# Adjacency attention over 16 graphs: stores of graphs 0 to 13 moved from ScalarE to SyncE

**Profiler page.** The page is one execution under the profiler, slowest core; times in us unless marked ns, Lnnn a source line. Parts: engine busy times, 40 slices in busy tenths (PEclk is TensorE's granted clock), DMA queues, the critical chain, the costliest instruction groups (busy, mean ns, idle before and its releaser), DMA issues.

```text
span 323.2 us, 7477 instructions
## 1 busy us (share of the span) xinstructions
PE 313.8 (97%) x2270; PEld 309.2 (96%) x2270; DVE 255.6 (79%) x636; ACT 253.7 (79%) x558; POOL 219.5 (68%) x314
## 2 busy tenths in 40 slices
PE   8989999999999999999999999999999999999992
PEld 8868999999999999999999999999999999989991
DVE  3796956978878697887969788786988878796875
ACT  3556858988888898888979888897988888586753
POOL 1766668598696969879697986869688682702113
PEclk9999999999999999999999999999999999999998
DMA  7825152261734517174450726237061733613013
GB/s 238 349 83 171 42 195 101 85 226 49 261 99 149 210 42 253 67 245 112 168 186 11 269 80 253 104 135 221 25 260 73 258 102 155 179 70 122 3 66 130
DMA packets 13773, 47.25 MB, mean 146 GB/s; under 512 B 1839, under 2 KB 3637, under 8 KB 11701
## 3 DMA queue, kind: packets, MB, share of 16 engines
q1 hardware_dynamic: 11029, 38.84, 35.4%
q10 hardware_dynamic: 2720, 8.13, 6.4%
HBM read 38.54 MB, written 8.42 MB: 145 GB/s over the span
## 4 chain that ended last, share of the span: by engine, by line
PE 87%; DVE 5%; DMA 2%; ACT 2%; issue 2%; POOL 1%; POOLq 0%; DVEq 0%; ACTq 0%
PE ps_a L598 10%; PE ps_a L599 10%; PE ps_a L597 10%; PE ps_u L680 9%; PE ps_u L684 8%; PE ps_u L682 8%; PE ps_u L698 8%; PE ps_u L696 8%; PE ps_u L697 8%; DVE alpha L1226 2%; DMA si_wide<-si_row 2%; PE ps_a L707 2%; PE ps_a L567 1%; PE ps_a L569 1%; PE ps_a L568 1%
## 5 line engine op out<-in xcount | busy, mean ns | idle before, releaser
L680 PE MATMUL ps_u<-g_hi,al_hi 128*128 128x258 f32 x240 | 68.2, 284 | 1.8 <-DVE al_lo L1237 1.4
L697 PE MATMUL ps_u<-v_lo,al_hi 128*128 128x256 f32 x240 | 67.7, 282 | 0.0
L684 PE MATMUL ps_u<-g_hi,al_lo 128*128 128x258 f32 x240 | 67.6, 282 | 0.0
L698 PE MATMUL ps_u<-v_hi,al_lo 128*128 128x256 f32 x240 | 67.6, 282 | 0.0
L682 PE MATMUL ps_u<-g_lo,al_hi 128*128 128x256 f32 x240 | 67.5, 281 | 0.0
L696 PE MATMUL ps_u<-v_hi,al_hi 128*128 128x256 f32 x240 | 67.5, 281 | 0.0
L680 PEld LDWEIGHTS ps_u<-g_hi,al_hi 128*128 128x128 f32 x240 | 45.2, 188 | 2.7 <-issue 1.8
L682 PEld LDWEIGHTS ps_u<-g_lo,al_hi 128*128 128x128 f32 x240 | 45.5, 190 | 0.0
L684 PEld LDWEIGHTS ps_u<-g_hi,al_lo 128*128 128x128 f32 x240 | 45.5, 189 | 0.0
L698 PEld LDWEIGHTS ps_u<-v_hi,al_lo 128*128 128x128 f32 x240 | 45.4, 189 | 0.0
L696 PEld LDWEIGHTS ps_u<-v_hi,al_hi 128*128 128x128 f32 x240 | 45.2, 188 | 0.1
(11 more groups left out here) (187 smaller groups left out, 911.0 us busy)
## 6 DMA issues: line engine op xcount, KB each, us to landing
adj_in<-adjT_dram SPq DMA_DIRECT2D x16, 1024.0 KB, 6.2
x_in<-x_dram SPq DMA_DIRECT2D x15, 512.0 KB, 4.8
xT_raw<-xT_dram SPq DMA_DIRECT2D x14, 512.0 KB, 3.4
out_dram<-res ACTq DMA_DIRECT2D x14, 512.0 KB, 4.9
si_wide<-si_row SPq DMA_DIRECT2D x15, 256.0 KB, 4.0
w_raw<-Wk_dram SPq DMA_DIRECT2D x2, 256.0 KB, 3.5
s_raw<-xT_dram SPq DMA_DIRECT2D x1, 512.0 KB, 5.2
xT_raw<-x_dram SPq DMA_DIRECT2D x1, 512.0 KB, 6.8
```

Of the source, the lines that this page charges most:

```text
L680: nc.tensor.matmul(bank[:, 0:U1], al_hi[u][:, j, cols], g2_hi[u][:, j, :], start=j == 0, stop=False)
L684: end = nc.tensor.matmul(bank[:, 0:U1], al_lo[u][:, j, cols], g2_hi[u][:, j, :], start=False, stop=j == NB - 1)
L697: nc.tensor.matmul(bank, al_hi[u][:, j, cols], v_lo[:, j, :], start=False, stop=False)
L698: end = nc.tensor.matmul(bank, al_lo[u][:, j, cols], v_hi[:, j, :], start=False, stop=j == NB - 1)
```

**Timings so far.**

| | before |
|---|---|
| median of 3 runs | 324.48 us (324.44 to 325.8) |
| the profiled execution | 325.13 us, span 323.2 us |
| granted TensorE clock, mean | 0.996 |
| PE busy | 313.8 us (97%) |
| DVE, ACT, POOL busy | 79%, 79%, 68% |
| chain that ended last | PE 87%, DVE 5%, DMA 2%, ACT 2%, issue 2% |
| queue q1 (SyncE) | 38.84 MB, 35.4% of 16 engines |
| queue q10 (ScalarE) | 8.13 MB, 6.4% |
| stores of res by ScalarE | x14, 512 KB each, 4.9 us to landing |

**Reference program.**

```python
Xw = X @ Wv + bv
sj = Xw @ aw[:d, 0]
si = Xw @ aw[d:, 0]
e = leaky_relu(sj[:, None, :] + si[:, :, None] + ab[0], negative_slope=0.2)
alpha = A * exp(e)
T = alpha / (sum(alpha, -1, keepdims=True) + 1e-12)
H, Xk = 0, X
for k in range(3):
    H = H + Xk @ Wk[k] + bk[k]
    Xk = T @ Xk
out = layernorm(X + relu(H))
```

**Change tried.** The stores of graphs 0 to 13 leave ScalarE's program. SyncE issues them, in each step between the load of the adjacency and the scores' way through DRAM, with the same wait for the four blocks of res. Behind the loop, the store of graph 12 stands ahead of the load of the last x and of the scores of graph 15, and the store of graph 13 behind the last load into x_in.

```diff
+            def store(q, g4, u):
+                sp.wait_ge(res_ready, done(g4, 4))
+                sp.dma_start(out_of[q, u], res_t[:, :, :].rearrange("p b d -> p (b d)")).then_inc(stored, 16)
+
-            def step(q1, q3, q4, g4, u, xT_next=True):
+            def step(q0, q1, q3, q4, g4, u, xT_next=True, stores=True):
                 if xT_next:
                     load_xT(q4, g4 + 16, u)
                 load_adj(q3, g4 + 12, 1 - u)
+                if stores:
+                    store(q0, g4 - 4, 1 - u)
                 spread_si(g4 + 8)
                 load_x(q1, g4 + 4, 1 - u)
...
             for g in range(LOOP_TO, G - 3):
                 single(g, xT_next=g + 4 < G)
+            store(LAST // PAR - 1, LAST4 - 12, 0)
             sp.wait_ge(x_split, done(LAST4, 4))
             sp.dma_start(xT_raw[:, :, :].rearrange("p k n -> p (k n)"), x_of[LAST // PAR, 1]).then_inc(last_x_loaded, 16)
             spread_si(LAST4)
             load_x(LAST // PAR, LAST4 - 4, 0)
+            store(LAST // PAR - 1, LAST4 - 8, 1)
...
-            def store(q, g4, u):
-                act.wait_ge(res_ready, done(g4, 4))
-                act.dma_start(out_of[q, u], res_t[:, :, :].rearrange("p b d -> p (b d)")).then_inc(stored, 16)
-
-            def finish(q, g4, u):
+            def finish(g4):
                 for b in range(NB):
                     normalise(g4, b)
-                store(q, g4, u)
...
                 normalise(g4 - 4, 2)
                 normalise(g4 - 4, 3)
                 g2_high(g4 + 8, u, 1)
-                store(q, g4 - 4, 1 - u)
                 leave_c21(g4 + 8, u, 1)
...
-            finish(LAST // PAR - 1, TWO - 4, 0)
+            finish(TWO - 4)
...
-            finish(LAST // PAR - 1, TWO, 1)
+            finish(TWO)
```

**Estimate beforehand.** The prediction took TensorE as the limit through the loop (busy 97% of the span, chain of waits 87% PE). Its terms, -0.2 + 1 + 5.4 = about +6 us, gave 330.7 us, range 327.3 to 335.5.

**Outcome.** Change in run time: +1.5%.

| | before | changed |
|---|---|---|
| median | 324.72 us (324.44 to 325.8, 4 runs) | 331.05 us (329.19 to 332.21, 4 runs) |
| ratio to before | | 1.0153, 95% interval 1.0109 to 1.0197 |
| span of the profiled execution | 323.2 us | 328.7 us (its time 330.48 us) |
| PE busy | 313.8 us | 316.3 us |
| granted clock, mean | 0.996 | 0.987 |

A forecast was written before the change was run, and what follows sets the result against it.

The forecast's parts named there:

- PE stops in the tail: Tail: late exponentials of graph 15 (298.5, +7.7 us) hold up graph 14's work; PE stops, end moves 5 to 5.5 us.
- The slack: Tail: the next V matmuls start at 299.64 with about 2.5 us to spare before late scores stop PE.
- A lower clock after PE's gap: Tail, behind PE's gap: a lower clock could add some time; no size given.
- Loop stores in one queue with the scores: Loop: the scores row may come up to 1 us later behind the store; 1 us put on all the loop.
- ScalarE's freed issue slots: Loop: taking the 0.34 us store issue from ScalarE gains about nothing, 0 to 0.3 us in all.
- -0.2 + 1 + 5.4: Whole kernel: ScalarE's freed issue -0.2, loop stores +1, tail +5.4, together about +6 us.

**Why the time came out in the range, and which steps of the prediction missed.**

The cause. One of the 14 moved stores made the kernel slower. In the tail SyncE waited for the normalised graph 12 and put its 512 KB store, and the 512 KB load of the last x, ahead of the 2 KB row with the scores of graph 15. The row was written at 290.08 instead of 286.05, its load followed after 3.49 us instead of 1.66 us, and the exponentials of graph 15 ran at 297.21 instead of 290.82. PE stood still for 3.64 us behind them, and the matmuls after this gap took 2.60 us longer, 2.1 us of it at half the clock. With only this store moved, in the kernel before, the time rose from 325.88 to 330.35 us, beside 330.81 us for the whole change; with all 14 stores on SyncE but this one behind the scores it was 325.03 us against 324.98.

**PE stops in the tail, because the exponentials of graph 15 precede the work of graph 14 on two engines: right, with the size off.** The prediction put the exponentials at 298.5 (+7.7 us) and the stall at 5 to 5.5 us. They ran at 297.21 (+6.4 us), and PE stood still for 3.64 us. The row's time behind the megabyte was estimated too long, some 3 us more than before where it was 1.8 us more (3.49 against 1.66), and the write was issued at 290.08, not near 290.9: the load was put near 295.5 and started at 293.57. The slack was put too low: PE's next product came 2.9 us later than before (301.01 against 298.08) on exponentials 6.4 us later, so 3.5 us were taken up and not 2.5. The wait named by the trace is also one product earlier than the one forecast: PE did not stop at the second products of graph 14 but at the weights' product of block 3 of graph 15, which needs the PSUM bank of block 1; that bank was emptied late, because ScalarE's copy out of it stood behind the late exponentials and VectorE's (g_lo) ran behind its first late work on alpha.

**A lower clock after PE's gap "could add some": a term that was left without a number, and it was 1.1 to 2.1 us.** PE idled from 297.4 to 301.0, the granted clock in the stretches fell from 1.0 to 0.5 (2.4 to 1.2 GHz) and stayed there to about 306.6; the matmuls from 301.01 to the first product into ps_b took 8.32 us instead of 5.72 us. With 28 matmuls on a constant tile in the gap the clock stayed at 1.0, the same stretch took 6.25 us (the 0.53 us over 5.72 is a late v_lo), and the time was 328.46 us instead of 331.05. So the clock made 2.1 us there, and 1.1 us in a second trace of the changed kernel, whose stretch took 7.35 us. The Trainium skill, TensorE: Matmul & The Clock Gate, section Part 1: The HAM clock gate, says that "the default state is throttled, and activity releases the throttle". The filled gap agrees: the same late inputs, no idleness, no fall of the clock.

**Loop stores in one queue with the scores: +1 us, wrong; no cost was measured.** The prediction feared that the row would come up to 1 us later behind the store. Over the 12 steps with a store, the load of the scores followed their write after 2.18 us in the mean, against 2.23 us with the store in ScalarE's queue, and the write ran 0.17 us earlier than before at the start of the loop and at its end. Only in the last loop step did the row come later behind the store in every trace, by 0.2 to 0.45 us (1.83 to 2.06 us in the five traces with the stores on SyncE, 1.61 us in the three without), and PE did not wait for it. The Trainium skill, DMA: Bandwidth & Descriptors, section Issuing engines are not separate DMA queues, says that transfers started by different engines run on the same 16 DMA engines and interleave, and that a second issuing engine only saves the time to issue. The loop agrees with it: 2.23 us with two queues, 2.18 us with one. In the tail a megabyte is issued just before the row, and with that megabyte behind the row the load followed after 1.59 us instead of 3.49. That the queue plays no part there too is argued from the loop, as no run issued the megabyte from ScalarE; which of its two transfers delays the row more was not tried either.

**ScalarE's freed issue slots gain about nothing: right.** With the stores on SyncE and the tail's order repaired the ratio was 1.0004 (0.9987 to 1.0021). PE was busy 40.00 of 40 us from 100 to 140 both before and after.

**A small gain was missed.** The last x is no longer loaded just behind the scores of graph 14. The exponentials that need these scores ran at 281.65 (their load issued at 277.49) instead of 282.35 (issued at 277.21), PE's wait of 0.4 us for VectorE's y (the sum that is normalised) vanished, and the tail ran 0.71 us ahead of before until the gap. Of this 0.18 us was there already at the product ahead of that wait (288.72 against 288.90).

So the sum forecast, -0.2 + 1 + 5.4 = about +6 us, and the measured one, -0.7 + 3.6 + 2.6 = +5.5 us of span, agree by luck, through errors that offset each other: the stall and the loop were put too high by 1.5 to 2 and 1 us, the stretch behind the gap was put at nothing where it was 2.6 (2.1 of it the clock's), and the early tail was left out.

The wait and the traffic are not equal partners. With the wait for graph 12 kept and the megabyte issued behind the scores, the time was 325.4 us, ratio 1.0033 (1.0002 to 1.0065), and PE waited 0.7 us. The load of the scores still started 3.2 us later than before, of which the slack ahead of PE took most. The exponentials came another 2.7 us later with the traffic (297.2 against 294.5), all of it outside the slack, and that brought the clock's part with it.

Left open: how long the spell at the lower clock lasts. It varied between executions of nearly the same gap: 3.4 us in three traces (301.3 to 304.7 in one, PE waiting 3.1 us) and 6.8 us in one (299.8 to 306.6, PE waiting 3.5 us). These ends are worked out from the mean clock of each stretch of 1 us. The medians of the single moved store were 328.83 us on one chip and 330.35 us on another, with their base 0.9 us apart too. The traces (329.18 and 330.58 us) place the difference ahead of the tail, which starts 1.5 us later in the second: in one step of the loop the load of the scores followed their write after 5.58 us instead of 2.71, and PE waited 1.3 us. That kernel has no store on SyncE in the loop. The changed kernel lost 0.8 us in two such steps in its second trace (4.61 and 3.91 us); what made these rows late is open.

**What to carry to other kernels.**

When a DMA issue moves to another engine, look for the one place where its wait and its bytes come ahead of a short dependent transfer: in the loop the same move showed no cost, in the tail it cost 1.5%. Put small transfers that a chain waits for ahead of bulk ones; with the same wait in front, that order alone was worth most of the loss (331.05 against 325.4 us). And give a forecast PE gap of some 3 us a second term, for the matmuls behind it at half the clock: here 1.1 to 2.1 us behind waits of 2.9 to 3.5 us.

**What the runs showed of the hardware beyond expectation.**

The clock's fall is not tied to the start of the gap: in the changed kernel it came at about 299.8, before PE had work again at 301.0; with the single moved store it came at about 301.3, after PE had started at 300.7, and ended 2 us earlier. The tails of the two kernels are the same there, so nearly equal gaps can cost times that differ by 1 us. From a 2 KB write to the issue of its dependent load it took 1.6 to 1.7 us in the three tails with no other transfer issued just before (1.66, 1.64 and 1.59 us), 3.3 to 3.6 us in the five tails right behind 1 MB, and 1.6 to 3.1 us from step to step in the loop of the kernel before, up to 5.6 us on the other chip.
